# Gated cross attention and mixture of experts on eight cores: the front in another order, rows placed by additions of zero, one context later, one quad's key rows issued by ScalarE

## Chip, cores and metric

The kernel runs on one Trainium2 chip, on all 8 NeuronCores, with the same program and each its own four of 32 batches. The metric is the device time in microseconds of the slowest core, the median over runs.

## What is computed

```python
# x (32, 56, 128), ctx_768 (32, 1500, 96), 16 heads of 8, 8 experts, 512 hidden
x = x + tanh(g_xattn) * xattn(layernorm(x), ctx_768, ctx_768, ...)
x = x + tanh(g_ffn) * moe(layernorm(x), ...)

def xattn(query, key, value, ...):
    q, k, v = query @ Wq + bq, key @ Wk + bk, value @ Wv + bv     # split in heads
    attn = softmax(einsum('bhqd,bhkd->bhqk', q, k) * SCALE)
    return merge(einsum('bhqk,bhkd->bhqd', attn, v)) @ Wo + bo

def moe(x, ...):                                     # two of eight experts count
    g = softmax(x @ Wg + bg) kept where among the top 2, divided by its sum
    h = gelu(einsum('btd,edh->bteh', x, W1) + b1)    # exact gelu
    return einsum('bte,bted->btd', g, einsum('bteh,ehd->bted', h, W2) + b2)
```

## The kernel before

**Tiling.** A core has four batches of 56 tokens, 224 tokens in two tiles of 112. A context has 1500 keys, as 12 tiles of 125. Keys and values are projected in blocks of four tiles (500 keys), three blocks g to a batch: `("key", b, g)` is one projection into a PSUM bank (L1049), `("value", b, g)` four products of a tile each (L1091). 16 heads times 56 queries are 896 columns, in two halves of 448.

**Maxes.** The softmax's shift is the largest score of a row. A max job (L1069) multiplies the masked queries q_h, 128 rows at a time, with a block of keys, and VectorE reduces the bank (L790). Batch 0 has six max jobs of two row tiles for its first half, then nine of one tile for its second. After the last of a half VectorE negates the maxes (L801), transposes them and (batch 0) copies them in four pieces of one partition into q_quad's last row, so that the score product subtracts them: `place_row`, L818. ScalarE does that for later batches (L661).

**Scores in three parts.** For accuracy a key is kept as a high part key_h, which ScalarE makes (L646, batches 0 and 1), a full copy key_full (L654) and a low part key_l, which POOL makes by subtraction (L551). `keys` takes per quad of heads the rows high, low, high. These rows change partitions, so they are copied by DMA: `copy_key_rows`, L441, three DMAs for a quad. SP issues all of them. For batch 0 quads 0 and 1 go block by block (18 DMAs of 62.5 KB), then quads 2 and 3 whole (6 of 187.5 KB). q_quad holds the queries' parts, spread by POOL (L514) from q_mix, which `select_quads` (L1102) makes with ScalarE's two copies (L722 to L727).

**Units.** The loop of the attention runs over 96 units (batch, half n, tile t). Unit u: TensorE's scores into one of three banks (`score_unit`, L1115), ScalarE's exp (L740). The first half (units 0 to 11 of batch 0) needs quads 0 and 1, the second (from unit 12) quads 2 and 3. Unit 4 waits for the key rows of block 1, unit 8 for those of block 2. A score needs the exp of three units before to be done.

**The order.** It is written out by hand. FRONT (L88) is a list of jobs ahead of unit 0, and WORK (L99) has for each batch and unit a string of jobs that come after its scores; TensorE, ScalarE and VectorE walk through both, each with its own part of a job. The letters: m max, r place a row, k key, v value, c round a context (batches 2 and 3 multiply rounded parts, ScalarE L670, POOL L564), w weigh (six units of products with the values, L1137), h a hidden layer of an expert, others for the second half of the layer. Key, value and some other jobs of the loop share the bank misc_ps: each waits until the one before it has been read (`claim`, L1043). FRONT_BANKS gives some of FRONT other banks.

**Ahead of FRONT** TensorE runs six warm-up products, transposes x, projects queries and makes key blocks 0 and 1 (L1257 to L1266). ScalarE issues the loads of key_w and query_w, later (L731) that of batch 2's context into the buffer of batch 0, behind the copy of value (0,2).

## Time and profile before

| | us |
|---|---|
| median of 3 runs | 134.46 |
| runs | 132.67, 134.53, 134.46 |
| the profiled execution | 132.51 |
| its span on core 2, the slowest | 130.7 |
| spans of cores 0 to 7 | 128.9, 129.7, 130.7, 128.5, 130.4, 129.0, 130.5, 129.5 |
| TensorE busy on core 2 | 122.2 (94%) |
| VectorE, ScalarE, POOL busy | 87.6, 88.1, 53.4 |

A span runs from a core's first to its last instruction; the time has in addition what lies around it, 1.8 us here. Times in rows are us from the start of the span, on core 2 where no other is named. PE is TensorE's matmul, DVE VectorE, ACT ScalarE, SPq and ACTq are the DMA queues of SP and ScalarE. A busy TensorE is not TensorE at its peak, as products are pipelined: a product's duration overlaps the next one's, and the chain shows what each adds.

### The profile page before, as it was taken

Reading aid. Unit: us, or ns where it says so; the run is one execution under the profiler, and the core shown is the slowest. Engines: PE = TensorE matmul, PEld = TensorE weight load, DVE = VectorE, ACT = ScalarE, POOL = GpSimd, SP = SyncE. Lnnn points to the kernel's source line nnn. Section 1 sums busy time; section 2 is a strip of 40 time slices with the busy share of each in tenths; the row PEclk is TensorE's granted clock in tenths of the full one; section 3 lists DMA queues with packets and bytes.
Section 4 is the critical chain, followed back from the end, with each engine's and each line's share of the span. In section 5 each row is a group of like instructions: output and inputs, shape, how many; then the busy total and the mean of one; then the engine's idle time right before and its main releaser. Section 6 shows DMA issues by size and latency. Waiting matters only on the chain.

```text
span 130.7 us, 3795 instructions; the slowest of 8 cores (128.5 to 130.7 us)
## 1 busy us (share of the span) xinstructions
PE 122.2 (94%) x1480; PEld 107.7 (82%) x1480; DVE 87.6 (67%) x200; ACT 88.1 (67%) x195; POOL 53.4 (41%) x70
## 2 busy tenths in 40 slices
PE   5899977699999999999999999999999899999980
PEld 5757936679788898988889898889999799999980
DVE  5839978299898887865856892595753476585440
ACT  3258587498889789998879779988666931178000
POOL 5449687028999969685294010005000012200000
PEclk9999999999999999999999999999999999999997
DMA  4992459995999579968949995890000000000000
GB/s 95 207 250 49 99 89 246 216 198 118 207 225 189 161 145 193 225 147 197 311 150 196 238 206 109 218 380 15 0 0 5 0 0 3 5 18 0 0 0 23
DMA packets 5632, 16.77 MB, mean 128 GB/s; under 512 B 1327, under 2 KB 2956, under 8 KB 5614
## 3 DMA queue, kind: packets, MB, share of 16 engines
q1 hardware_dynamic: 5214, 15.68, 50.2%
q10 hardware_dynamic: 400, 0.85, 2.6%
q8 instruction: 12, 0.20, 0.6%
q14 instruction: 6, 0.05, 0.1%
HBM read 7.15 MB, written 0.11 MB: 56 GB/s over the span
## 4 chain that ended last, share of the span: by engine, by line
PE 80%; SPq 5%; DMA 5%; DVE 4%; issue 1%; POOL 1%; ACT 1%; POOLq 0%
PE work_ps L1133 17%; PE pv_ps L1148 16%; PE work_ps L1087 12%; PE work_ps L1220 11%; PE work_ps L1236 11%; PE misc_ps L1098 5%; SPq L444 5%; DMA keys<-key_h 5%; DVE keys L980 2%; PE misc_ps L1064 1%; PE misc_ps L1067 1%; PE misc_ps L1065 1%; POOL key_l L559 1%; PE misc_ps L1160 1%; PE pv_ps L1058 1%
## 5 line engine op out<-in xcount | busy, mean ns | idle before, releaser
L797 DVE TENSOR_REDUCE part_max<-work_ps 128x1 f32<-128x500 f32 (+1 forms) x78 | 51.9, 710 | 18.0 <-PE work_ps L1087 17.5
L740 ACT ACTIVATE prob_all<-work_ps 125x448 f32<-125x448 f32 x96 | 46.9, 548 | 10.4 <-PE work_ps L1133 9.5
L1133 PEld LDWEIGHTS work_ps<-q_quad,keys 97*125 97x125 f32 x192 | 30.7, 187 | 8.8 <-issue 3.5
L1133 PE MATMUL work_ps<-q_quad,keys 97*125 97x224 f32 x192 | 35.2, 283 | 2.5 <-DMA keys<-key_h 1.8
L1087 PE MATMUL work_ps<-key_h,q_h 128*128 128x500 f32 x84 | 30.6, 412 | 0.0
L1148 PE MATMUL pv_ps<-prob_all,val_gelu 125*17 125x112 f32 x768 | 21.5, 260 | 0.0
L1148 PEld LDWEIGHTS pv_ps<-prob_all,val_gelu 125*17 125x17 f32 x768 | 17.4, 97 | 2.7 <-issue 0.8
L559 POOL TENSOR_TENSOR key_l<-key_full,key_h 128x500 fp32r<-128x500 f32 x12 | 15.0, 1260 | 8.0 <-ACT key_full L654 7.5
L1220 PE MATMUL work_ps<-x2T,w 128*128 128x112 f32 x128 | 16.4, 275 | 0.0
L1087 PEld LDWEIGHTS work_ps<-key_h,q_h 128*128 128x128 f32 x84 | 14.2, 191 | 2.2 <-issue 1.3
L1220 PEld LDWEIGHTS work_ps<-x2T,w 128*128 128x128 f32 x128 | 15.3, 192 | 0.0
L499 POOL TENSOR_TENSOR rstd<-var_eps,minus_half 112x1 f32<-112x1 f32 x4 | 2.2, 550 | 24.0 <-DVE var_eps L782 24.0
L1098 PE MATMUL misc_ps<-query_w,ctx_gelu 97*125 97x128 f32 x88 | 11.4, 272 | 0.0
L1098 PEld LDWEIGHTS misc_ps<-query_w,ctx_gelu 97*125 97x125 f32 x88 | 10.6, 187 | 0.2
L532 POOL TENSOR_TENSOR lexp<-euler,logit 112x8 f32<-112x8 f32 x2 | 3.3, 1650 | 15.9 <-DVE logit L881 15.9
L931 DVE SCALAR_TENSOR_TENSOR x_out<-work_ps,gates_all,x_out 112x128 f32<-112x128 f32 x16 | 5.6, 350 | 6.2 <-PE work_ps L1236 5.8
L522 POOL TENSOR_TENSOR q_quad<-q_mix,query_w 96x224 fp32r<-96x224 f32 x16 | 8.5, 559 | 1.1 <-ACT q_mix L725 1.1
L569 POOL TENSOR_TENSOR ctx_l<-ctx_gelu,ctx_h 97x500 fp32r<-97x500 f32 x6 | 7.5, 1256 | 2.1 <-ACT ctx_h L676 2.1
L547 POOL TENSOR_TENSOR key_h<-key_full,zero 128x500 fp32r<-128x500 f32 x6 | 6.1, 1018 | 5.5 <-ACT key_full L654 5.5
L681 ACT ACTIVATE val_gelu<-misc_ps 125x512 f32<-125x512 f32 x11 | 6.6, 600 | 2.5 <-PE misc_ps L1098 2.4
L1236 PE MATMUL work_ps<-w,ctx_gelu 128*112 128x128 f32 x64 | 8.0, 274 | 0.1
L667 ACT ACTIVATE q_quad<-max_rows 1x128 fp32r<-1x128 f32 (+1 forms) x24 | 7.0, 294 | 1.0 <-DVE max_rows L815 0.6
(121 smaller groups left out, 141.9 us busy)
## 6 DMA issues: line engine op xcount, KB each, us to landing
keys<-key_h SPq DMA_DIRECT2D x28, 187.5 KB, 4.0
w<-W_dram SPq DMA_DIRECT2D x8, 512.0 KB, 8.3
keys<-key_l SPq DMA_DIRECT2D x14, 187.5 KB, 4.1
ctx_gelu<-ctxT_dram SPq DMA_DIRECT2D x2, 562.5 KB, 6.6
keys<-key_h SPq DMA_DIRECT2D x12, 62.5 KB, 2.9
ctx_gelu<-ctxT_dram SPq DMA_DIRECT2D x3, 187.5 KB, 4.4
ctx_gelu<-ctxT_dram ACTq DMA_DIRECT2D x1, 562.5 KB, 6.5
keys<-key_l SPq DMA_DIRECT2D x6, 62.5 KB, 2.7
```

The source lines that it names most:

```text
L522: last = nc.gpsimd.tensor_tensor(out=q_quad[b % 2][0:3 * QR, g].rearrange("p (h q) -> p h q", q=NQ), in0=q_mix[:, g:g + 1, tokens].to_broa ...
L559: nc.gpsimd.tensor_tensor(out=key_l[b % 2][:, tiles].rearrange("c t p -> c (t p)"), in0=key_full[:, i % NG], in1=key_h[b % 2][:, tiles].re ...
L569: nc.gpsimd.tensor_tensor(out=ctx_l[:, i % 2], in0=ctxT[b % 2][:, GT * g:GT * g + GT].rearrange("c t p -> c (t p)"), in1=ctx_h[:, i % 2].b ...
L667: last = nc.scalar.activation(row_place(b, n, k), row_block(n, k), ACT.Copy)
L740: nc.scalar.activation(prob_of(u), scores_ps[0:KP, u % SB, 0:HALF], ACT.Exp, scale=SCALE).then_inc(exp_done, 1)
L797: nc.vector.reduce_max(part_max[:, m0:m1, g], max_banks(b, i), AX_X).then_inc(max_reduced, 1)
L1087: last = mm(banks[:, m - m0], q_h[b % 2][:].rearrange("p h q -> p (h q)")[:, m * P:(m + 1) * P], key_h[b % 2][:, GT * g:GT * g + GT], star ...
L1098: last = mm(bank[0:KP, t * D:(t + 1) * D], ctxT[b % 2][:, GT * g + t], wv_rows, start=True, stop=True)
L1133: last = mm(scores_ps[0:KP, u % SB, (g % 2) * QN:(g % 2 + 1) * QN], keys[0:KS, b % 2, g, t], q_quad[b % 2][0:KS, g], start=True, stop=True)
L1148: last = mm(pv_ps[VW * j:VW * j + VC, r * PQ:(r + 1) * PQ], val[b % 2][:, t, J * r + j, :], prob_of(u)[:, j * PQ:(j + 1) * PQ], start=(t = ...
L1220: last = mm(bank[:, sl * TP:(sl + 1) * TP], w1[:, e, sl * P:(sl + 1) * P], x2T[:, t * TP:(t + 1) * TP], start=True, stop=True)
L1236: last = mm(second_bank(k), gelu[t][:, e, sl * TP:(sl + 1) * TP], w2[:, e, sl * D:(sl + 1) * D], start=(sl == 0), stop=(sl == SL - 1))
```

## The change

- **FRONT and its banks**: key (0,1) moves into FRONT. Ahead of FRONT TensorE makes key (0,0) in two halves around the first transpose and no longer has its seventh warm-up product. Value (0,0) comes first, query 1, select and value (0,1) later.
- **WORK**: another order of the same jobs.
- **Loads**: query_w comes in two DMAs, wv in one of its own with its own semaphore.
- **q_quad**: its readiness is told after each half, and a unit waits only for its own half. value_ones stands later on POOL.
- **Rows**: VectorE places them by adding a broadcast zero instead of a copy.
- **Third quad**: ScalarE issues its three key row DMAs of batch 0 after unit 1's exp; SP has only the fourth quad's.
- **Batch 2's context**: ScalarE issues its load after unit 3's exp.
- **Warm-up** products have 192 instead of 208 columns and write into a max bank.

```diff
-    FRONT = [("max", 0, 0), ("query", 1), ("max", 0, 1), ("key", 0, 2), ("max", 0, 2), ("value", 0, 0),
-             ("max", 0, 3), ("select",), ("max", 0, 4), ("value", 0, 1), ("max", 0, 5), ("value", 0, 2),
+    FRONT = [("value", 0, 0), ("max", 0, 0), ("key", 0, 1), ("max", 0, 1), ("query", 1), ("max", 0, 2), ("key", 0, 2),
+             ("max", 0, 3), ("value", 0, 1), ("max", 0, 4), ("select",), ("max", 0, 5), ("value", 0, 2),
              ("key", 1, 0), ("row", 0, 0), ("key", 1, 1)]
-    FRONT_BANKS = {("key", 0, 0): "pv", ("key", 0, 1): "second", ("key", 0, 2): "pv", ("value", 0, 1): "pv",
-                   ("key", 1, 0): "first", ("key", 1, 1): "pv"}
-    WARM, WARM_COLS = 6, 208
+    FRONT_BANKS = {("key", 0, 0): "pv", ("value", 0, 0): "second", ("key", 0, 1): "pv", ("key", 0, 2): "second",
+                   ("value", 0, 1): "pv", ("key", 1, 0): "first", ("key", 1, 1): "pv"}
+    WARM, WARM_COLS = 6, 192
     WORK = [
-        ("mm", "vmm", "m", "", "vmm", "m", "kmm", "", "", "rw", "mmmcc", "v", "m", "m", "cmk", "mmwm", "",
-         "mm", "k", "m", "mrmw", "mm", "", "mk"),
+        ("m", "m", "mvmm", "m", "vm", "m", "", "mkm", "mm", "rc", "wm", "mmvmcm", "", "", "w", "", "mmm", "",
+         "km", "", "mr", "mwc", "mm", "mkm"),
...
-            for quad in range(QUADS // 2, QUADS):
-                copy_key_rows(0, quad, slice(0, KT), k_copied[0][1])
+            copy_key_rows(0, QUADS - 1, slice(0, KT), k_copied[0][1])
...
             act.dma_start(key_w[:], key_in).then_inc(key_w_loaded, 16)
-            act.dma_start(query_w[:], query_in).then_inc(query_w_loaded, 16)
+            first, end = QUERY_AT["wv"]
+            act.dma_start(query_w[:, 0:first], query_in[:, 0:first]).then_inc(query_w_loaded, 16)
+            act.dma_start(query_w[:, first:end], query_in[:, first:end]).then_inc(wv_loaded, 16)
...
+            def third_quad_rows():
+
+                act.wait_ge(k_l_ready, NG)
+                for n, part in enumerate((key_h[0], key_l[0], key_h[0])):
+                    act.dma_start(keys[n * QR:(n + 1) * QR, 0, 2].bitcast(F32), part[2 * QR:3 * QR].bitcast(F32)
+                                  ).then_inc(k_copied[0][1], 16)
...
-                if job == ("value", 0, NG - 1):
-                    act.wait_ge(k_projected, NG)
-                    act.dma_start(ctxT[0][0:KD], ctxT_in[2][0:KD].rearrange("c (t p) -> c t p", p=KP)
-                                  ).then_inc(ctx_loaded[0], 16)
...
+                if u == 3:
+                    act.wait_ge(k_projected, NG)
+                    act.wait_ge(val_done, NG)
+                    act.dma_start(ctxT[0][0:KD], ctxT_in[2][0:KD].rearrange("c (t p) -> c t p", p=KP)
+                                  ).then_inc(ctx_loaded[0], 16)
                 if u == 1:
+                    third_quad_rows()
                     act.wait_ge(later_loaded, 16)
...
                 for k in range(P // RB):
-                    last = nc.vector.tensor_copy(row_place(0, n, k), row_block(n, k))
+                    zeros = zero[RB * k:RB * k + 1].rearrange("p (m c) -> p m c", c=1).to_broadcast([1, MH - n, RB])
+                    last = nc.vector.tensor_tensor(row_place(0, n, k), row_block(n, k), zeros, ALU.add)
...
             pe.wait_ge(key_w_loaded, 16)
+            first_key_half(0)
             transpose_x(0)
-            keep_warm()
+            first_key_half(1)
             project_queries(0)
-            key_job(0, 0)
             transpose_x(1)
-            key_job(0, 1)
```

`first_key_half(n)` is one product of wk_rows with half of block 0's columns; the second tells ScalarE that the block is there. Batches 1 to 3 of WORK are reordered in the same way.

## Rows read from the trace of the kernel before

**Rows 1.** Busy time by stretch: PE, PEld, DVE, ACT, POOL, PEclk, DMA share, GB/s

```profile
17.00:19.00 2.00, 1.30 (x5) 0.29 (x3) 1.70 (x6) 1.76 (x5) 1.36 (x3) 1.00 0.59 80
22.00:26.00 4.00, 2.18 (x17) 1.99 (x17) 1.56 (x3) 1.84 (x5) 0.03 (x1) 1.00 1.01 217
45.00:88.00 43.00, 43.00 (x656) 37.93 (x648) 30.22 (x62) 37.32 (x85) 18.44 (x22) 1.00 0.81 206
```

**Rows 2.** The chain that ended last: start, duration, what

```profile
9.62 1.26 POOL key_l L559
10.90 0.59 SPq L444
...
17.85 6.00 DMA keys<-key_h
```

**Rows 3.** DMA issues, 10.5 to 14.6 and 14.6 to 18.4 us: median to landing last

```profile
keys<-key_h SPq DMA_DIRECT2D x4, 62.5 KB, 2.0
...
ctx_gelu<-ctxT_dram ACTq DMA_DIRECT2D x1, 562.5 KB, 6.5
```

**Rows 4.** The chain on core 4, 17 to 34 us

```profile
26.81 4.24 DMA keys<-key_h
```

**Rows 5.** Timeline of PE: start, duration, group; this is unit 12's scores

```profile
31.52 0.46 PE L1133 MATMUL work_ps<-q_quad,keys 97*125 97x224 f32 x2
```

**Rows 6.** The chain again, on TensorE: what each piece adds

```profile
6.53 0.37 PE pv_ps L1242 x2
...
24.37 0.88 PE misc_ps L1098 x8
25.25 0.45 PE work_ps L1087 x2
...
36.16 0.43 PE work_ps L1133 x4
```

**Rows 7.** Timeline of all engines in the front

```profile
7.20 1.02 PE L1058 MATMUL pv_ps<-ctx_gelu,key_w 97*128 97x500 f32 x2
7.77 0.62 DVE L992 TENSOR_TENSOR q_h<-q_full,query_w 128x448 fp32r<-128x448 f32 x1
7.81 1.38 POOL L508 TENSOR_TENSOR q_h<-q_full,query_w 128x448 fp32r<-128x448 f32 x1 [1.40 <-DVE q_full L987]
...
8.98 0.70 PE L1087 MATMUL work_ps<-key_h,q_h 128*128 128x500 f32 x2
```

**Rows 8.** Timeline of DVE, 9 to 30 us, shapes kept apart

```profile
9.72 7.22 DVE L797 TENSOR_REDUCE part_max<-work_ps 128x2 f32<-128x1000 f32 x6 [1.33 <-PE work_ps L1087]
16.98 0.17 DVE L810 TENSOR_REDUCE neg_max<-part_max 128x4 f32<-128x12 f32 x1
...
17.53 1.28 DVE L822 CAST q_quad<-max_rows 1x128 fp32r<-1x128 f32 x4
```

**Rows 9.** Timeline of ACT from 18 us

```profile
18.88 0.61 ACT L654 ACTIVATE key_full<-pv_ps 128x500 f32<-128x500 f32 x1
...
28.20 1.42 ACT L740 ACTIVATE prob_all<-work_ps 125x448 f32<-125x448 f32 x3
```

**Rows 10.** Groups of DVE by shape: busy, mean ns

```profile
L922 DVE TENSOR_TENSOR x_out<-misc_ps,x 112x128 f32<-112x128 f32 x2 | 0.6, 280 | 0.0
```

**Rows 11.** Timeline of all engines, 14 to 26 us

```profile
15.01 2.12 POOL L522 TENSOR_TENSOR q_quad<-q_mix,query_w 96x224 fp32r<-96x224 f32 x4 [1.08 <-ACT q_mix L725]
...
16.62 0.60 ACT L681 ACTIVATE val_gelu<-misc_ps 125x512 f32<-125x512 f32 x1 [0.73 <-PE misc_ps L1098]
16.63 0.37 ACTq L731 DMA_DIRECT2D ctx_gelu<-ctxT_dram  x1
```

**Rows 12.** POOL's line 508: duration min/median/max in ns, first and last start

```profile
L508 POOL TENSOR_TENSOR q_h<-q_full,query_w x7: 932/941/1376, 7.8 to 52.7; 128x448 fp32r<-128x448 f32 x7
```

**Rows 13.** SP's line 444, 10 to 30 us: issue time min/median/max in ns

```profile
L444 SPq DMA_DIRECT2D keys<-key_h x17: 507/590/1166, 10.9 to 29.7; - x17
```

**Rows 14.** Timeline of SP's queue from 22 us

```profile
23.71 1.80 SPq L444 DMA_DIRECT2D keys<-key_h  x2
```

More of the change, by code:

```diff
@@ L85, in gated_xattn_moe @@
     MAX_JOBS += [[(m, m + 1, g) for g in range(NG) for m in range(MH)] + SECOND_MAX] * (B - 1)
[L88 to L89 removed]
+    FRONT = [("value", 0, 0), ("max", 0, 0), ("key", 0, 1), ("max", 0, 1), ("query", 1), ("max", 0, 2), ("key", 0, 2),
+             ("max", 0, 3), ("value", 0, 1), ("max", 0, 4), ("select",), ("max", 0, 5), ("value", 0, 2),
              ("key", 1, 0), ("row", 0, 0), ("key", 1, 1)]
     KEYS_BY_ACT = 2
[L92 to L94 removed]
+    FRONT_BANKS = {("key", 0, 0): "pv", ("value", 0, 0): "second", ("key", 0, 1): "pv", ("key", 0, 2): "second",
+                   ("value", 0, 1): "pv", ("key", 1, 0): "first", ("key", 1, 1): "pv"}
+    WARM, WARM_COLS = 6, 192
     WORK = [
[L100 to L107 removed]
+        ("m", "m", "mvmm", "m", "vm", "m", "", "mkm", "mm", "rc", "wm", "mmvmcm", "", "", "w", "", "mmm", "",
+         "km", "", "mr", "mwc", "mm", "mkm"),
+        ("", "m", "km", "mrwm", "m", "mcvm", "mm", "wmmm", "", "km", "", "", "mmcvmrm", "", "cwm", "mvmm",
+         "m", "", "kmm", "", "", "rw", "m", "mm"),
+        ("km", "", "w", "mm", "", "vm", "", "", "w", "a", "m", "m", "dm", "w", "p", "m", "mm", "", "vm", "",
+         "r", "wm", "", "vym"),
+        ("", "m", "tm", "wl", "", "mmm", "", "w", "ghr", "", "h", "h", "", "g", "w", "", "gh", "hg", "h", "",
+         "g", "w", "s", "hb")]
     GW = SL * TP
@@ L215, in gated_xattn_moe @@
         query_w_loaded = sem("query_w_loaded")
+        wv_loaded = sem("wv_loaded")
         later_loaded = sem("later_loaded")
@@ L326, in jobs_after @@
             return steps[units[u][0], u % STEPS]
-        order = [("key", 0, 0), ("key", 0, 1)] + FRONT
+        order = [("key", 0, 0)] + FRONT
         for u in range(len(units)):
@@ L521, in spread_quads @@
                 for g in range(QUADS):
-                    last = nc.gpsimd.tensor_tensor(
+                    half = nc.gpsimd.tensor_tensor(
                         out=q_quad[b % 2][0:3 * QR, g].rearrange("p (h q) -> p h q", q=NQ),
@@ L526, in spread_quads @@
                         op=ALU.mult)
-                last.then_inc(q_quad_ready, 1)
+                    if g % 2:
+                        half.then_inc(q_quad_ready, 1)
             def gate_exponentials(t):
@@ L580, in _ @@
             pool.wait_ge(consts_ready, 4)
-            for t in range(TILES):
-                root(0, t)
+            root(0, 0)
+            pool.wait_ge(ln_done[0], 1)
+            root(0, 1)
             pool.wait_ge(query_w_loaded, 16)
-            value_ones(0)
-            value_ones(1)
             pool.wait_ge(q_copied[0], 1)
@@ L593, in _ @@
             split_low(0, 2)
+            value_ones(0)
+            value_ones(1)
             spread_quads(0)
@@ L713, in _ @@
             key_job(0, 0)
-            key_job(0, 1)
-            act.wait_ge(q_projected, 2)
-            nc.scalar.activation(q_full[:, TP:TOK], query_bank(1), ACT.Identity, bias=bq_c
-                                 ).then_inc(q_copied[1], 1)
-            for t in range(TILES):
-                act.wait_ge(q_copied[t], 1)
-            nc.scalar.activation(q_round[:], q_full[:], ACT.Copy).then_inc(q_rounded, 1)
-            for job in FRONT:
+            for job in FRONT:
+                if job == ("query", 1):
+                    act.wait_ge(q_projected, 2)
+                    nc.scalar.activation(q_full[:, TP:TOK], query_bank(1), ACT.Identity, bias=bq_c
+                                         ).then_inc(q_copied[1], 1)
+                    for t in range(TILES):
+                        act.wait_ge(q_copied[t], 1)
+                    nc.scalar.activation(q_round[:], q_full[:], ACT.Copy).then_inc(q_rounded, 1)
                 if job == ("select",):
@@ L1067, in key_job, with first_key_half @@
                     mm(bank[:, 0:CK], wk_h[:], ctx_l[:, i % 2], start=False, stop=True).then_inc(k_projected, 1)
+            def first_key_half(n):
+                half = slice(n * GT // 2, (n + 1) * GT // 2)
+                if n == 0:
+                    claim(("key", 0, 0))
+                    pe.wait_ge(ctx_part[0], 16)
+                    pe.wait_ge(ctx_ones_loaded, 32)
+                last = mm(bank_of(("key", 0, 0))[:, n * CK // 2:(n + 1) * CK // 2], wk_rows, ctxT[0][:, half],
+                          start=True, stop=True)
+                if n == 1:
+                    last.then_inc(k_projected, 1)
             def max_job(b, i):
@@ L1093, in value_job @@
                 if (b, g) == (0, 0):
-                    pe.wait_ge(query_w_loaded, 16)
+                    pe.wait_ge(wv_loaded, 16)
                 if b >= 2 and g == 0:
@@ L1105, in select_quads @@
                 pe.wait_ge(q_split, 1)
-                pe.wait_ge(*read_of(("key", 0, 1)))
+                pe.wait_ge(*read_of(("key", 0, 2)))
                 for g in range(QUADS):
@@ L1241, in keep_warm @@
             def keep_warm():
-                mm(pv_ps[:, 0:WARM_COLS], warm[:, 0:P], warm[:, 0:WARM_COLS], start=True, stop=True)
+                mm(max_ps[:, MB - 1, 0:WARM_COLS], warm[:, 0:P], warm[:, 0:WARM_COLS], start=True, stop=True)
             def transpose_x(t):
```

12 lines of the change are left out of this document (1 added, 11 removed).

## The prediction

> **What bounds the kernel now.** I read the busy time per engine in stretches first. TensorE is busy for all 43 us from 45 to 88 us, but for 1.30 of 2 us around 18 us and for 2.18 of 4 us around 24 us [rows 1]. From 34 us on an edit pays only by work taken off TensorE, and this one takes none off there: WORK holds the same letters in another order. What can be won lies ahead of unit 12, as idle time of TensorE and as work ahead of 18 us.
>
> The chain of waits names the cause of the gap at 24 us. POOL has the first low part at 10.88; SP starts at 10.90 and issues one copy of key rows after another, one each 0.63 us. The twelfth, issued at 17.85, lands 6.00 us later, at 23.85, and unit 4 starts [rows 2]. Such a copy lands in 2.0 us while little else moves, and the 562.5 KB of batch 2's context, which ScalarE issues at 16.63, need 6.5 us in that stretch [rows 3, 11]. Cores that lose less at unit 4 lose it at unit 12: on core 4 the copy issued at 26.81 lands 4.24 us later, and unit 12 starts then, at 31.05 [rows 4]. On core 2 it starts at 31.52 [rows 5]. That start is my yardstick.
>
> **Prices of TensorE's pieces**, from the chain: value job 0.88 and a key job, of about as many columns, the same, max job of two tiles 0.45 (of one 0.23), the scores of a unit 0.22 [rows 6]. A weigh job, of 48 products, I take at 1.27. By these prices the old order has 7.51 us of pieces from unit 4 to unit 12 and takes 31.52 - 23.89 = 7.63, so I stretch by 1.02.
>
> **The front.** Before, block 0's key job stands at 7.20 and the first max job at 8.98, though VectorE has the heads at 8.39; VectorE's six maxes run from 9.72 for 7.22 us [rows 7, 8]. Now block 0's keys are made in halves around the first transpose. Only the first half (0.44) is won ahead of it, and the seventh warm-up product (0.37 [rows 6]) goes. The heads (8.39) then set the first max job; the value job ahead of it runs 7.5 to 8.4. It starts at 8.45, so VectorE starts at 9.2, 0.5 earlier. The later maxes wait for key block 1 (10.6), key block 2 (12.8) and select, which moves behind the fourth max job and runs 13.8 to 14.65; I get 9.2 to 16.55 for the six, a gain of 0.4. Block 0's low part waits on POOL for its product of heads (7.81, 1.38 long [rows 7]), so SP starts at about 10.5, also 0.4 earlier. TensorE ends batch 1's two key jobs at 17.8, and ScalarE has copied them at 19.1 instead of 19.49 [rows 9]. The load that is split costs ScalarE one more issue of about 0.4 at 1.6 us, while it waits for its weights; value_ones moves into POOL's gap ahead of q_quad; both I count at nothing, and without the cover they cost 0.4 and 0.5. The warm-up products are 8% shorter, which I count at nothing: the transposes wait for xn anyway. Should the clock rise later for it, I allow 0.5.
>
> **Rows placed by additions.** The four casts take 1.28 [rows 8]. An addition of 128 elements is nearest to 280 ns [rows 10], so 4 x 0.28 = 1.12, a gain of 0.16. From the negation's start to the first cast there are 0.55 us [rows 8], so rows are placed at 16.6 + 0.55 + 1.12 = 18.3 instead of 18.81. The trace shows what may go wrong: VectorE's product of heads (two SBUF inputs) runs at 7.77 for 0.62, and POOL's product beside it takes 1.376 where its sisters take 0.94 [rows 7, 12]. One waited for the other. The Trainium skill (SBUF — State Buffer, section Who interferes with whom) says that a VectorE instruction with two SBUF inputs and a GpSimd one that reads SBUF lock each other out for whole instructions, and that a cast can do so too. The trace agrees for this pair. What it would do here is rival 3; the sum takes 1.12, since VectorE was the one not held at 7.77.
>
> **ScalarE's issues.** After unit 1's exp ScalarE issues three copies of 187.5 KB. SP's issue of such a copy takes 590 ns [rows 13], two of them 1.80 in the busy stretch [rows 14]; ScalarE's issue of a context takes 0.37 [rows 11]. I take 0.59 + 0.04, the same transfer, so 1.9 us for three, with 0.37 and 0.90 as bounds. Behind them on ScalarE stand the tanh, unit 2's exp, the copy of value (1,0), unit 3's exp and the context's issue. In numbers: exps 0 and 1 start at 19.1 and 19.55 (pitch 0.45 [rows 9]), the issues go 19.6 to 21.5, exp 2 starts at 21.65, the value copy (0.60 [rows 11]) ends at 22.75. TensorE: unit 0 at 18.35, unit 1 at 18.8, unit 2 with "mvmm" 19.25 to 21.05, units 3 and 4 to 21.7. Then the value job behind unit 4 must have misc_ps, which that late copy holds: it waits until 22.8, 1.1 us. This is the new stall, and everything of TensorE's queue stands behind it. From there to unit 12 the new WORK has 7.96 us of pieces: 30.9.
>
> **Does the rest stay hidden?** SP's twelfth copy is issued at 17.45 and lands in 2.0 to 3.8 us, by 21.3, ahead of unit 4. SP's 18 copies for quads 0 and 1 end at 21.9, then three follow instead of six, issued by 23.8, landed by about 28: unit 12 has 3 us in hand. These, the third quad and the context are 1.9 MB from 19.6 on; at 217 GB/s [rows 1] that is 8.8 us, so the context is in by 28.4 to 29.8. ScalarE wants it for the rounding behind unit 9, at about 27.8, and stands until then; the units up to 12 need only exps up to 9, so until about 30 TensorE loses nothing. Past SP's queue the moved issues take nothing: SP next waits for batch 1's low parts.
>
> **The sum.** Unit 12 at 30.9 against 31.52 (core 2) and 31.05 (core 4). By then the new order has done 11.31 us of pieces since unit 0 and the old one 10.41: 0.90 x 1.02 = 0.92 more. Core 2 gains 0.62 + 0.92 = 1.5 and core 4 1.1. After it TensorE stays full, as before. The slowest core gives the time, and core 4 had ended 0.4 ahead of core 2, so 1.4 is off. The profiled execution took 132.51 us with a span of 130.7: that becomes 131.1 and 129.3. The runs shown are 132.67, 134.46 and 134.53, with a median of 134.46; the execution lies with the lowest. The same gain off the median is 133.1. I give **131.9 us**, between the two and nearer the profiled one.
>
> **Rivals.**
> 1. *ScalarE issues cheaply*, 0.37 each [rows 11]. For it: its own row. Against: that is another kind of transfer, and SP needs 0.59 for this kind [rows 13]. Then exp 2 starts at 21.0, TensorE waits 0.4 and the gain is 2.1: 131.2.
> 2. *The move gives next to nothing*: ScalarE's issues take 0.90, like SP's slow ones [rows 14], or the context lands a us behind 30. For it: landings of 6.00 and 4.24 us once the queues are full [rows 2, 4]. 0.9 goes again, the gain is 0.5: 132.8. It decides from 0.8 an issue.
> 3. *The additions and POOL lock each other out in turn*, which ends slower. From 15.75 POOL works through q_quad's four products (0.53 each [rows 11]), a product of heads (0.94) and a split (1.26 [rows 2]). If each addition waits for one of them and then lets the next in, they end at 17.6, 18.4, 19.6 and 21.2; unit 0 starts just behind, ScalarE's late copy ends at 25.1 instead of 22.75, and all is 2.35 later: 0.95 lost, 134.2. For it: 1.376 against 0.94. Against: there POOL was held and not VectorE, and once only. It decides from rows placed at about 19.7. The Trainium skill's rule above would make this its outcome if both engines always take turns. If only the first addition waits, as the longest cast may have, 0.3 goes.
>
> **Chances.** The forecast 0.5 (gain 0.7 to 1.9), rival 1 0.2, rival 2 0.17, rival 3 0.13. A measurement of this kernel tells about 2%, 2.7 us, from no change. Faster by more than that: the upper part of rival 1, where the front pays more too, and the part of the forecast in which the median falls on the lower level, 0.25. Slower: the worst part of rival 3, 0.08. Within 2%: 0.67. The range goes from rival 1 with 1.4 more, the front's gain and both stalls at nothing, 129.8, to rival 3, 134.3.
>
> **What would show it.** VectorE's first max at 9.2 and its sixth done near 16.6; placing in 1.1 us (rival 3: over 2.5, single additions over 0.5); unit 0 at 18.3; no scores waiting for key rows at units 4 and 12; three issues by ScalarE from 19.6 with 0.6 each and exp 2 right behind them; a value job waiting 1.1 us at 22; ScalarE idle for the context near 28 and TensorE not. A gap at unit 13 that ends with the context, or any new gap from 34 us on, such as a rounding that waits for batch 3's context, would make the forecast wrong.

## The result and the profile after

| | before | after |
|---|---|---|
| median, us | 133.56 (4 runs beside) | 141.3 |
| runs | 132.42 to 134.53 | 142.85, 139.94, 140.62, 141.97 |
| ratio, 95% interval | | 1.063 [1.044, 1.081] |
| span of core 2 in the profiled execution | 130.7 | 135.7 |
| spans of all cores | 128.5 to 130.7 | 135.7 to 141.0 |

The changed kernel is 6% slower. The forecast was 131.9 with a range to 134.3. In some executions, of either kernel, the cores of a die run longer at a lower granted clock; medians count them and ratios don't, and as the profiled execution (142.85 us) is one of them I read core 2, whose span is among the shortest.

What is said of all cores below was seen on all eight. The timeline of VectorE after, core 2, beside [rows 8], and under it the same stretch in the chain of waits (start, duration, what):

```profile
9.28 7.34 DVE L810 TENSOR_REDUCE part_max<-work_ps 128x2 f32<-128x1000 f32 x6 [0.81 <-PE work_ps L1111]
16.65 0.17 DVE L823 TENSOR_REDUCE neg_max<-part_max 128x4 f32<-128x12 f32 x1
16.86 0.31 DVE L828 STREAM_TRANSPOSE max_rows<-neg_max 128x128 f32<-128x128 f32 x1
17.20 5.66 DVE L836 TENSOR_TENSOR q_quad<-max_rows,zero 1x128 fp32r<-1x128 f32 x4
```

```profile
17.20 0.56 DVE q_quad L836
...
17.77 0.56 DVE q_quad L836
...
18.34 4.22 DVE q_quad L836
...
22.57 0.30 DVE q_quad L836
```

The first max stands at 9.28 and the sixth ends at 16.62: 9.2 and 16.55 were forecast. Then the four additions take 5.66 us where 1.12 was forecast, and nearly all of it is the third, 4.22. On the eight cores the first three take 5.34 to 5.36. What POOL does meanwhile, in its timeline on the same core:

```profile
16.01 2.17 POOL L522 TENSOR_TENSOR q_quad<-q_mix,query_w 96x224 fp32r<-96x224 f32 x4 [0.80 <-ACT q_mix L736]
18.14 0.98 POOL L508 TENSOR_TENSOR q_h<-q_full,query_w 128x448 fp32r<-128x448 f32 x1
19.09 2.43 POOL L560 TENSOR_TENSOR key_l<-key_full,key_h 128x500 fp32r<-128x500 f32 x2
21.48 0.93 POOL L508 TENSOR_TENSOR q_h<-q_full,query_w 128x448 fp32r<-128x448 f32 x1
```

From 16.01 to 22.41 POOL has no idle time. The third addition ends 0.15 us after that run does, while POOL's own products keep their length (0.93 and 0.98 against 0.94 [rows 12]). TensorE, by its timeline and by the busy time in stretches (columns as in [rows 1]):

```profile
23.00 0.73 PE L1156 MATMUL work_ps<-q_quad,keys 97*125 97x224 f32 x2 [5.07 <-DVE q_quad L836]
...
28.51 1.14 PE L1122 MATMUL misc_ps<-query_w,ctx_gelu 97*125 97x128 f32 x8 [0.28 <-ACT val_gelu L692]
...
37.74 1.08 PE L1111 MATMUL work_ps<-key_h,q_h 128*128 128x500 f32 x2 [1.32 <-DVE part_max L810]
```

```profile
18.00:22.00 4.00, 0.00 (x0) 0.00 (x0) 3.99 (x2) 1.16 (x3) 4.00 (x5) 0.71 0.43 103
22.00:26.00 4.00, 3.00 (x11) 2.77 (x12) 2.30 (x5) 1.09 (x2) 0.41 (x1) 0.50 0.81 175
26.00:30.00 4.00, 3.72 (x27) 3.38 (x26) 2.51 (x5) 2.31 (x6) 0.00 (x0) 0.94 0.90 206
...
45.00:88.00 43.00, 43.00 (x634) 37.99 (x623) 31.10 (x62) 37.34 (x87) 24.69 (x27) 1.00 0.79 190
```

TensorE stands still for 5 us, its granted clock falls while it does (0.71 in the first stretch), and in the next one it works at 0.50, 1.2 GHz instead of 2.4. From 45 to 88 us it is as full as before. ScalarE's issues of the third quad, on the timeline of its queue:

```profile
24.62 0.59 ACTq L678 DMA_DIRECT2D keys<-key_h  x1
25.25 1.27 ACTq L678 DMA_DIRECT2D keys<-key_l  x1
26.55 0.73 ACTq L678 DMA_DIRECT2D keys<-key_h  x1
```

They take 2.59 us, 2.7 with the pauses between, against the 1.9 forecast (2.3 to 2.8 on the eight cores). So three things differ from the forecast at first sight: the placing, the clock after it and the price of the issues. Whether the third quad and the late context cost more behind them can't be read here, since the hold covers it.

### The profile page after: what moved, and what is told of

Read it like the earlier page. It is cut to its first block, busy times and chain, and to the rows that moved or that the text cites. A ratio compares the mean times of both kernels' runs of the same rounds, so it can differ in the third digit from the quotient of the medians.

```text
span 141.0 us, 3798 instructions; the slowest of 8 cores (135.7 to 141.0 us)
## 1 busy us (share of the span) xinstructions
PE 128.6 (91%) x1480; PEld 114.1 (81%) x1480; DVE 93.2 (66%) x200; ACT 88.3 (63%) x195; POOL 53.3 (38%) x70
## 4 chain that ended last, share of the span: by engine, by line
PE 81%; DVE 11%; DMA 3%; SPq 1%; issue 1%
PE work_ps L1156 16%; PE pv_ps L1171 14%; PE work_ps L1111 14%; PE work_ps L1243 10%; PE work_ps L1259 10%; DVE q_quad L836 6%; PE misc_ps L1122 6%; DVE part_max L810 4%; DMA ctx_gelu<-ctxT_dram 3%; PE pv_ps L1088 1%; PE work_ps L1122 1%; PE misc_ps L1076 1%; PE misc_ps L1079 1%; PE misc_ps L1077 1%; PE misc_ps L1183 1%
## 5 line engine op out<-in xcount | busy, mean ns | idle before, releaser
L1156 PE MATMUL work_ps<-q_quad,keys 97*125 97x224 f32 x192 | 34.4, 290 | 5.1 <-DVE q_quad L836 5.1
L1111 PE MATMUL work_ps<-key_h,q_h 128*128 128x500 f32 x84 | 33.6, 447 | 1.4 <-DVE part_max L810 1.3
L1171 PE MATMUL pv_ps<-prob_all,val_gelu 125*17 125x112 f32 x768 | 22.5, 268 | 0.0
L1171 PEld LDWEIGHTS pv_ps<-prob_all,val_gelu 125*17 125x17 f32 x768 | 18.3, 100 | 2.3 <-ACT prob_all L747 0.4
L1111 PEld LDWEIGHTS work_ps<-key_h,q_h 128*128 128x128 f32 x84 | 15.6, 204 | 4.6 <-DVE part_max L810 2.4
L836 DVE TENSOR_TENSOR q_quad<-max_rows,zero 1x128 fp32r<-1x128 f32 (+1 forms) x8 | 8.1, 1014 | 0.1
L953 DVE TENSOR_TENSOR ctx_gelu<-work_ps,later 128x448 f32<-128x448 f32 x8 | 5.0, 624 | 4.8 <-PE work_ps L1243 4.8
L508 POOL TENSOR_TENSOR q_h<-q_full,query_w 128x448 fp32r<-128x448 f32 x7 | 6.9, 993 | 2.7 <-DVE q_full L1001 2.7
## 6 DMA issues: line engine op xcount, KB each, us to landing
keys<-key_h SPq DMA_DIRECT2D x26, 187.5 KB, 3.9
keys<-key_l SPq DMA_DIRECT2D x13, 187.5 KB, 3.9
ctx_gelu<-ctxT_dram SPq DMA_DIRECT2D x2, 562.5 KB, 6.8
keys<-key_h SPq DMA_DIRECT2D x12, 62.5 KB, 2.0
ctx_gelu<-ctxT_dram SPq DMA_DIRECT2D x3, 187.5 KB, 4.8
ctx_gelu<-ctxT_dram ACTq DMA_DIRECT2D x1, 562.5 KB, 4.4
keys<-key_l SPq DMA_DIRECT2D x6, 62.5 KB, 2.0
```

What stands on the lines that cost most here:

```text
L836: last = nc.vector.tensor_tensor(row_place(0, n, k), row_block(n, k), zeros, ALU.add)
L1111: last = mm(banks[:, m - m0], q_h[b % 2][:].rearrange("p h q -> p (h q)")[:, m * P:(m + 1) * P], key_h[b % 2][:, GT * g:GT * g + GT], star ...
L1156: last = mm(scores_ps[0:KP, u % SB, (g % 2) * QN:(g % 2 + 1) * QN], keys[0:KS, b % 2, g, t], q_quad[b % 2][0:KS, g], start=True, stop=True)
L1171: last = mm(pv_ps[VW * j:VW * j + VC, r * PQ:(r + 1) * PQ], val[b % 2][:, t, J * r + j, :], prob_of(u)[:, j * PQ:(j + 1) * PQ], start=(t = ...
```

## The experiments

In the texts written ahead of the runs "adds" are the additions and "placing" the four operations that put row 0 into q_quad. A ratio is that to the kernel before, run beside it on the same chip, with its 95% interval. None of these kernels leaves out a part of the computation. Two of them have no ratio.

### The additions, or POOL beside them?

**e1: the changed kernel with the copies back.**

```diff
-                    last = nc.vector.tensor_tensor(row_place(0, n, k), row_block(n, k), zeros, ALU.add)
+                    last = nc.vector.tensor_copy(row_place(0, n, k), row_block(n, k))
```

> The changed kernel with the four rows of each half placed by copies, as before; all else stays changed. Theory A (ports): VectorE's instruction shares its second way into SBUF with POOL, and POOL's run of nine products from 16 to 22.4 us (q_quad, heads, two low parts, heads) lets nothing in. A copy of 128 elements held POOL off in the kernel before, its first one took 581 ns, so it needs the shared ports too: then the copies also wait for the end of POOL's run, placing takes 4 to 5.6 us and the time stays at 139 to 141. Theory B (the addition itself is slow, or is the only form that waits): the copies take 1.3 us, unit 0 starts 4.3 us earlier, and the time falls by at least 4.3 us, with the clock's part by some 7, to 133 to 135.

138.72 us (4 runs, beside 132.79), ratio 1.046 [1.038, 1.055]. Copies are held just as long. VectorE on core 0, and its chain there:

```profile
17.08 5.43 DVE L835 CAST q_quad<-max_rows 1x128 fp32r<-1x128 f32 x4
```

```profile
18.10 4.17 DVE q_quad L835
```

So what holds VectorE isn't that it adds. POOL's run in this kernel goes from 15.89 to 22.18 without a pause. I had expected 139 to 141; the kernel is a little faster than that, and the reason is in the second half, whose four copies, of 96 elements each, are not held. Core 0, beside POOL's subtraction that runs from 32.93 to 34.19:

```profile
33.89 1.03 DVE L835 CAST q_quad<-max_rows 1x96 fp32r<-1x96 f32 x4
```

**e2: the kernel before with the additions alone.**

```diff
-                    last = nc.vector.tensor_copy(row_place(0, n, k), row_block(n, k))
+                    last = nc.vector.tensor_tensor(row_place(0, n, k), row_block(n, k), zeros, ALU.add)
```

> The kernel before with nothing changed but the placing of rows by additions. There POOL works until 18.03 and has nothing from 18.03 to 18.67, so theory A: the first addition waits until 18.03, as the first copy did, the others fit into POOL's pause at 0.29 each, placing takes 1.4 to 1.7 us instead of 1.28, and the time is within 0.5 us of before. If two of the four fall behind 18.67, VectorE waits for POOL's two low parts, until 22, and the time is 3 us over before. Theory B (the addition itself is slow): placing takes some 5.6 us here as well and the time is 4 us or more over before.

134.52 us (4 runs, beside 132.79), ratio 1.014 [1.002, 1.025]. The four additions take 2.53 us on core 0 where the casts took 1.28 [rows 8] and I had expected 1.4 to 1.7. POOL in this kernel, core 0:

```profile
16.78 0.94 POOL L508 TENSOR_TENSOR q_h<-q_full,query_w 128x448 fp32r<-128x448 f32 x1
18.36 2.51 POOL L559 TENSOR_TENSOR key_l<-key_full,key_h 128x500 fp32r<-128x500 f32 x2 [0.64 <-ACT key_full L654]
```

POOL has a pause from 17.72 to 18.36, in which it waits for ScalarE's copy of a key block. The kernel before has the same pause of 0.64 us, from 18.03 to 18.67 on core 2. Of its four casts, 1.28 us together from 17.53, the first takes 581 ns, so that it ends at 18.11, just behind POOL's product, and the others 220 to 222, in the pause. In e2 the first addition takes 0.65 us, the next two 0.28 each, and the fourth, begun at 18.48 beside POOL's first subtraction, 1.27: it gets in between the two subtractions, though POOL doesn't pause there.

The new order has select later, and with it POOL's products of q_quad, which start at 16.01 instead of 15.01, and the first of batch 1's key blocks is copied at 18.20 instead of 18.53. POOL then no longer waits for it: the pause is gone, and with it the place where VectorE got in. value_ones has no part in that, as POOL idles for 0.80 us behind it.

**e4: the changed kernel, with that pause put back by hand.**

```diff
             spread_quads(0)
+            pool.wait_ge(rows_placed, 1)
             spread_heads(1, 0)
```

> The changed kernel, additions and all, with one more wait: POOL starts its product of heads behind q_quad only when the rows are placed. Theory A: POOL's run ends at 18.2 us, so the third addition waits about 0.5 us instead of 4.2, placing takes 1.7 us, unit 0 starts at 19 and the clock holds; POOL's low parts of batch 1 come later by less than 0.8 us, which nobody waits for yet. A wait added makes the kernel 5 to 7 us faster, 133 to 136. Theory B: placing stays at 5.6 us, POOL is later by 4, and the time is 140 or more.

135.68 us (4 runs, beside 132.79), ratio 1.017 [1.007, 1.027]: one wait more, and the kernel is some 6 us faster than the changed one. Core 0's VectorE and POOL:

```profile
16.95 1.72 DVE L837 TENSOR_TENSOR q_quad<-max_rows,zero 1x128 fp32r<-1x128 f32 x4
```

```profile
18.74 0.94 POOL L508 TENSOR_TENSOR q_h<-q_full,query_w 128x448 fp32r<-128x448 f32 x1 [0.83 <-DVE q_quad L837]
```

The first two additions still take 0.55 each, beside the products of q_quad; the third and the fourth, with POOL waiting, 0.28 and 0.30. The 0.28 of [rows 10] was the right price of an addition that stands alone.

**e3: the changed kernel, row 0 placed by a maximum over one element.** The value is the same; the instruction is a reduction.

```diff
-                    last = nc.vector.tensor_tensor(row_place(0, n, k), row_block(n, k), zeros, ALU.add)
+                    last = nc.vector.tensor_reduce(row_place(0, n, k), row_block(n, k).rearrange(
+                        "p m (c a) -> p m c a", a=1), AX_X, ALU.max)
```

> The changed kernel with rows placed by a maximum over an axis of one element: the same values, one SBUF input, and no copy. Theory A: a reduction doesn't need the shared ports, all four take about 0.25 each while POOL runs, placing ends 1.0 to 1.2 us after it starts, unit 0 starts at 18.3 and the clock doesn't fall at 20 us; time 132 to 134. The Trainium skill (SBUF — State Buffer, section Who interferes with whom) says that tensor_reduce never contends. Theory B (a slow write of one partition of rounded numbers): the reductions take as long as the additions, 5.6 us, and the time stays at 140.

136.53 us (4 runs, 133.91 to 138.25, beside 132.79); no ratio. The 132 to 134 that I expected is reached by one run alone. The placing is cured; core 0's VectorE and POOL:

```profile
17.09 1.16 DVE L835 TENSOR_REDUCE q_quad<-max_rows 1x128 fp32r<-1x128 f32 x4
```

```profile
17.98 0.94 POOL L508 TENSOR_TENSOR q_h<-q_full,query_w 128x448 fp32r<-128x448 f32 x1
18.88 2.47 POOL L560 TENSOR_TENSOR key_l<-key_full,key_h 128x500 fp32r<-128x500 f32 x2
```

It takes 1.16 us on all eight cores, with POOL working through as in the changed kernel. The trace agrees here with the Trainium skill (SBUF — State Buffer, section Who interferes with whom), by which a reduction never contends with GpSimd on this chip. The kernel is still slower than the one before, so placing isn't all: the value job waits for ScalarE on all eight cores (0.65 to 1.41 us), and unit 8 for key rows on seven (0.26 to 2.02). On core 3 the eighteenth copy of key rows, of 62.5 KB, is issued at 22.43 and lands 6.34 us later, and the DMA engines are busy throughout (columns as in [rows 1]):

```profile
22.00:24.00 2.00, 0.73 (x7) 0.55 (x6) 1.27 (x3) 1.63 (x5) 0.54 (x1) 1.00 0.98 225
24.00:26.00 2.00, 2.00 (x17) 1.88 (x16) 1.05 (x2) 1.64 (x4) 0.00 (x0) 1.00 1.02 226
26.00:28.00 2.00, 1.10 (x4) 0.25 (x2) 1.81 (x5) 1.70 (x4) 0.00 (x0) 1.00 0.99 219
```

### The clock

**e8: the changed kernel, with sixteen warm-up products in TensorE's wait for unit 0.**

```diff
+                    if u == 0:
+                        pe.wait_ge(max_reduced, FIRST_PAIRS)
+                        for i in range(16):
+                            keep_warm()
                     pe.wait_ge(rows_placed, 2 * b + n + 1)
```

> The changed kernel as it is, additions included, with 16 more warm-up products ahead of unit 0's wait for the rows (they write a bank that is free). TensorE then works for 5 us of the wait instead of standing. If the clock that falls to 0.5 after the wait costs what its rows suggest (on core 2, from 20 to 27 us pieces take 0.39 and 0.45 instead of 0.22 and 0.23), placing stays at 5.65 us, the granted clock stays at 1.0 from 18 to 30 us, and the time falls by 2 to 3 us below the changed kernel's 141.3 median, to 138 to 139. If the clock is no part of it, the time stays.

140.61 us (4 runs, beside 133.61), ratio 1.058 [1.052, 1.064]. The clock is held (core 2: the products, 32 instructions for sixteen products, unit 0, and the stretch in which the changed kernel had 0.50):

```profile
18.30 5.44 PE L1269 MATMUL work_ps<-prob_all 128*128 128x192 f32 x32 [0.52 <-ACT key_full L658]
23.44 0.51 PE L1160 MATMUL work_ps<-q_quad,keys 97*125 97x224 f32 x2
```

```profile
22.00:26.00 4.00, 4.00 (x29) 3.87 (x28) 2.47 (x5) 1.00 (x2) 0.26 (x1) 1.00 0.81 176
```

I had expected 138 to 139; it gains 0.7 us, and the intervals of the two ratios overlap. The trace has two reasons. Unit 0 stands behind the products in TensorE's queue and starts at 23.44 instead of 23.00. And at full pace TensorE meets ScalarE's issues sooner: the value job waits 0.70 us on this core instead of 0.28. From unit 0 to unit 5 it takes 5.55 us against 6.71 in the changed kernel, so the clock did cost 1.16 us there; the half clock had covered part of the wait for ScalarE.

### The third quad and the context

**e5: e3, with the first transpose ahead of both halves of the first key job**, so that the transpose doesn't wait for the context's load on cores where that is late.

```diff
-            first_key_half(0)
             transpose_x(0)
+            first_key_half(0)
             first_key_half(1)
```

> The changed kernel with rows placed by one-element maxima (as in e3_reduces) and one product moved: the first transpose of x comes ahead of both halves of block 0's keys, not between them. Theory C (the front waits for a load): the first half stands in front of the transpose and waits for block 0's context and ones, which land at 5.4 to 6.4 us by core; where they land late, or TensorE's products still take twice as long, the whole front is up to 1.7 us late. Then this kernel has VectorE's first max at 9.3 to 9.7 on every core, no core at 11, and its median is 1 us below e3_reduces (136.5), 135.0 to 135.8, with less spread. Theory D (the late cores of the changed kernel come from the clock alone): the late first maxes stay on some cores and the median stays within 0.5 of e3_reduces.

135.39 us (4 runs, beside 133.61), ratio 1.010 [1.002, 1.018]. I take it as the base of the next ones. Its unit 8 waits for key rows for 0.28, 0.30 and 1.40 us on cores 4, 3 and 5 and on no other, but cores 0 and 7 have their first max at 11.2 and 11.1, which theory C had excluded; more on that below.

**e6: e3 with the third quad's copies issued by SP again, the context still late.**

```diff
-            copy_key_rows(0, QUADS - 1, slice(0, KT), k_copied[0][1])
+            for quad in range(QUADS // 2, QUADS):
+                copy_key_rows(0, quad, slice(0, KT), k_copied[0][1])
...
-                    third_quad_rows()
```

> e3_reduces with the third quad's copies of key rows issued by SP again, behind the 18 of quads 0 and 1; batch 2's context still late. Theory E (the moved copies compete): in e3_reduces ScalarE's three copies and the context run beside SP's, SP's eighteenth lands 6.65 us after its issue and unit 8 waits 1.9 us on core 7, and ScalarE's 1.9 us of issues hold unit 2's exp. Without them both waits go: no wait of a score for key rows at units 4 and 8, no wait of a value job for val_gelu at 22 us, and the median falls by 2 to 3 us, to 133.5 to 134.5. A wait at unit 12 may come, as SP's last copy is issued at about 25.5 and lands by 30, ahead of unit 12 at 29.5 to 30: up to 0.5 us. Rival (the late context alone fills the queues): unit 8 waits as before, only the value job's wait goes, and the gain is 1 us or less.

137.36 us (4 runs, 134.79 to 137.58, beside 133.61); no ratio. The 133.5 to 134.5 that I expected isn't reached. The value job no longer waits, as the rival said, but key rows come late on every core but one: at unit 8 on cores 1, 2, 3, 4 and 6, by 1.45 to 2.77 us, and at unit 12 on cores 0, 2 and 5, by 2.33 to 2.73. On core 7 unit 12 waits 2.12 us for POOL's q_quad.

**e7: the kernel before, with batch 2's context issued behind unit 3's exp, and nothing else.**

```diff
-                if job == ("value", 0, NG - 1):
+                if u == 3:
                     act.wait_ge(k_projected, NG)
+                    act.wait_ge(val_done, NG)
                     act.dma_start(ctxT[0][0:KD], ctxT_in[2][0:KD].rearrange("c (t p) -> c t p", p=KP)
```

> The kernel before with nothing changed but the place of the load of batch 2's context: behind unit 3's exp. If it was that load that made the copies land 6.0 us after their issue, unit 4 no longer waits for key rows (0.2 to 1.8 us by core before) and its copies land in 2 to 3 us. Unit 12 still waits for the last of SP's 24 copies, issued at 26.2 and landing by 30, so the time gains 0 to 0.8 us: 132.0 to 132.8 against 132.8. Rival: the load is merely moved onto the copies of quads 2 and 3 and unit 12 waits longer, 0 to 1 us slower.

137.59 us (5 runs, beside 133.61), ratio 1.037 [1.032, 1.041]. This single edit costs 3.7% in the old kernel, where I had expected something between 0.8 us won and 1 us lost. Unit 4 no longer waits (its cause in [rows 2] was indeed the context), and unit 12 pays for it, by 2.44 to 5.22 us on all eight cores. TensorE and the chain on core 0:

```profile
33.77 0.76 PE L1134 MATMUL work_ps<-q_quad,keys 97*125 97x224 f32 x2 [4.25 <-DMA keys<-key_h]
```

```profile
22.14 1.62 SPq L444
...
25.13 1.38 SPq L444
...
27.49 6.23 DMA keys<-key_h
```

The context's 562.5 KB now fall on the copies of quads 2 and 3. SP's issues slow from 0.59 to up to 1.62 us, the copy issued at 27.49 lands 6.23 us later, and behind the 4.25 us of TensorE's wait its pieces take 0.45 and 0.39 us instead of 0.23 and 0.22 until about 38 us (granted clock 0.50 from 34 to 38).

**e11: e5 with the context issued where it was**, behind the copy of value (0,2); ScalarE still issues the third quad.

```diff
+                if job == ("value", 0, NG - 1):
                     act.wait_ge(k_projected, NG)
...
-                if u == 3:
```

> e5_transpose_first with batch 2's context loaded where the kernel before has it, behind the copy of value (0,2), at about 16.5 us; ScalarE still issues the third quad's copies. Theory E (any place for the context between 16 and 30 us makes some key rows late): now unit 4 waits 0.5 to 2 us again, units 8 and 12 less than in e5 (1.4), ScalarE doesn't stand for the context at its first rounding; the median is within 1 us of e5's 135.4. Rival (the late context is the loss): no wait worth a us anywhere and 133.5 or less.

134.4 us (10 runs, beside 133.83), ratio 1.012 [1.007, 1.017]. Unit 4 waits for key rows again (0.56 to 1.62 us on seven cores) and unit 8 on most of them (up to 1.89). Against e5's 1.010 the place of the context makes no difference, though in e7 it cost 3.7%. The two parts seem to belong together: once ScalarE has issued the third quad (19.4 to 21.9 in e11, on the six cores whose front isn't late), a late context has less left to hold up. That reason is argued, not shown.

**e9 and e10.** e9 is e5 with warm-up products of 208 columns as before. e10 is e9 with the third quad issued by SP and the context behind unit 8, with the roundings that need it moved to units 14 and 16.

```diff
-    WARM, WARM_COLS = 6, 192
+    WARM, WARM_COLS = 6, 208
```

```diff
-                if u == 3:
+                if u == 8:
                     act.wait_ge(k_projected, NG)
```

> e5_transpose_first (one-element maxima, transpose ahead of the key halves) with the warm-up products 208 columns wide again instead of 192, and nothing else. In the kernels with the old front VectorE's first max starts by 10.04 us on all 24 cores profiled; with the new front 11 of 56 cores have it at 10.8 to 12.2, as TensorE's products take twice their time until about 10 us there. Theory D (shorter warm-up lets the clock rise later on some cores): with 208 columns no core is later than 10.1, and the median goes from 135.4 to 134.2 to 134.8. Rival (what counts is the seventh product that went, or chance): late cores stay, one in five, and the median stays within 0.5.

> A try for a kernel that is faster than both. One-element maxima, transpose first, 208 columns, the third quad's copies back on SP, and batch 2's context not behind unit 3's exp but behind unit 8's; the first two roundings of it move from units 9 and 11 to 14 and 16. If copies of key rows and the context fill the same queues between 16 and 30 us, and no place there is free (theory E), then outside of it all waits for key rows shrink: unit 4 and 8 wait for nothing, unit 12 at most 1 us (SP's last copy issued at 25.5 lands by 29.5), no value job waits at 22 us. Time 131.5 to 133, against 132.8 to 133.6 of the kernel before. Rival: the copies of 187.5 KB alone take so long that unit 12 still waits over 2 us: 134 or more.

e9: 136.63 us (4 runs, 134.47 to 137.7, beside 133.83), ratio 1.013 [0.999, 1.027], no different from e5; core 7 has its first max at 11.52, so late cores stay, against theory D. e10: 141.49 us (5 runs), ratio 1.057 [1.045, 1.069], where I had expected 131.5 to 133. My hope was that the context clears the copies. It doesn't: unit 12 waits for key rows on all eight cores, 1.79 to 5.27 us, the clock falls behind that, and a key job then waits 1.9 us for its rounded context on every core. Core 1:

```profile
36.05 1.60 PE L1156 MATMUL work_ps<-q_quad,keys 97*125 97x224 f32 x6 [5.27 <-DMA keys<-key_h]
43.20 0.49 PE L1079 MATMUL misc_ps<-ctx_l,wk_h 97*128 97x500 f32 x1 [0.51 <-POOL ctx_l L571]
51.77 0.50 PE L1079 MATMUL misc_ps<-ctx_l,wk_h 97*128 97x500 f32 x1 [1.88 <-POOL ctx_l L571]
```

### What remains: the front alone

**e12: the new order and nothing of the rest.** e11 with the third quad back on SP and 208 columns; row 0 is placed by maxima over one element.

> The new front alone: the front's new order, with the transpose of the first tile ahead of both key halves, row 0 placed by maxima over one element (which GpSimd's run does not hold up), 208-column warm-up products, and batch 2's context and the third quad's key rows both back where the kernel before has them (the context load right after the last value half, the third quad's copies issued by SyncE). Nothing of the computation is left out. Theory of three costs (placing, late copies, cores whose first maxima come late): all three are gone, so what is left is the earlier start. The same with ScalarE issuing the third quad measured 134.4, with waits of 0.6 to 1.6 us for the first batch's later key rows at unit 4 and of 0.5 to 1.9 us at unit 8; with ScalarE free the value job no longer waits, and unit 4 and unit 8 wait no longer than in the kernel before. I expect 132.5 to 134 beside 133.7, within 1% of the kernel before. Rival: the order of the jobs itself costs something behind the front that none of the three explains; then the time is above 135 with no wait at units 0, 4, 8 or 12 longer than in the kernel before.

132.51 us (12 runs, two of them 150.28 and 151.04, beside 133.14), ratio 0.996 [0.993, 1.000]: the one version that isn't slower, by 0.4%, at the edge of what so many runs can tell. Spans are 127.8, 129.3, 127.6, 128.7, 127.8, 128.7, 128.2 and 130.6. Core 2, whose unit 12 starts at 30.64 by the chain:

```profile
18.71 0.45 PE work_ps L1155 x2
...
30.64 0.65 PE work_ps L1155 x6
```

Unit 12's forecast was 30.9, with a stall at ScalarE that e12 doesn't have; core 2's span falls by 3.1 us, the longest by only 0.1. By TensorE's timeline unit 12 starts 1.04 us earlier there than before (30.48 for 31.52); where the rest of the 3.1 comes from I haven't read. Two cores keep the gain back. Core 7 waits for key rows at unit 4, and core 1's TensorE works at half pace through the front (core 1, and core 0 for comparison):

```profile
23.89 0.48 PE L1155 MATMUL work_ps<-q_quad,keys 97*125 97x224 f32 x2 [1.84 <-DMA keys<-key_h]
```

```profile
3.56 2.28 PE L1264 MATMUL work_ps<-prob_all 128*128 128x208 f32 x6
5.95 0.42 PE L1270 MATMUL misc_ps<-key_w,xn 112*128 112x112 f32 x1
6.68 2.01 PE L1087 MATMUL pv_ps<-ctx_gelu,key_w 97*128 97x250 f32 x4 [0.30 <-DMA ctx_gelu<-ctxT_dram]
```

```profile
3.55 1.55 PE L1264 MATMUL work_ps<-prob_all 128*128 128x208 f32 x6
5.95 0.29 PE L1270 MATMUL misc_ps<-key_w,xn 112*128 112x112 f32 x1 [0.84 <-DVE xn L799]
6.07 1.08 PE L1087 MATMUL pv_ps<-ctx_gelu,key_w 97*128 97x250 f32 x4
```

The slow warm-up isn't what sets core 1 apart. Cores 3, 6 and 7 run all of it as slowly, and so do six of the eight cores of the kernel before; but there the key halves already take 1.20 to 1.33 us, and here 2.01. Every core runs its first products at half pace and comes to full pace later, on most between about 4.2 and 7.5 us, on core 1 only at about 10. Such a late core has its first max at 10.8 us or later instead of 8.9 to 10.1. In the profiles of the eleven kernels with the new front it is 15 of 88 cores: 13 of 64 with 192 columns, 2 of 24 with 208. In the three with the old front it is none of 24, the latest at 10.04. So with the new front TensorE sometimes comes to full pace late, and a time that is the slowest core's feels one such core.

## Why the prediction was wrong

On core 2 the loss has exact places. e12 has the same order without the three other edits (and with wider warm-up products and the first transpose ahead of both key halves), so its unit starts are near what the changed kernel should have had. The starts are those of TensorE's timeline.

| | e12, core 2 | after, core 2 | lost there |
|---|---|---|---|
| unit 0 | 18.71 | 23.00 | 4.29 |
| unit 5 | 23.24 | 29.71 | 2.18 |
| unit 11 | 28.23 | 34.70 | 0.00 |
| unit 12 | 30.48 | 38.65 | 1.70 |
| span | 127.6 | 135.7 | 8.17 by unit 12, 8.1 at the end |

- **The front** was right on core 2: first max 9.28 against 9.2, sixth done 16.62 against 16.55, SP's first issue 10.50 against 10.5.
- **Rows placed by additions** is the step that failed: "the sum takes 1.12, since VectorE was the one not held at 7.77". It took 5.66. The 280 ns of [rows 10] are the price of an addition with POOL idle (0.28 and 0.30 in e4). One overlap, at 7.77, was read as a rule of who waits. There VectorE had begun first; at the placing POOL has, and in the new order it works on without a pause. This gives the 4.29 of the table: 5.66 against e12's 1.16, less the 0.2 by which this front was earlier. The prediction counted with the later select, and never asked what it does to POOL's pause from 18.03 to 18.67.
- **Rival 3**, given 0.13, had the right pair of engines, the right side and the wrong size; its signs (placing over 2.5, single additions over 0.5) came. It let additions in in turn and ended them at 21.2; the third was passed over at three ends of POOL's products, and they ended at 22.86. It had 2.9 us lost at the placing and 2.35 at unit 12; the table has 4.29 and 8.17.
- **The clock behind the wait** was in no step. The granted clock is 0.50 from 22 to 26 us, and together with the next point this is the 2.18 of the table: with the clock held (e8) 1.16 of it goes, and 1.02 stays.
- **ScalarE's issues** were mis-sized: 2.7 us against 1.9, which is my upper bound of 0.90 for each, though a single one, that of key_l, costs 1.27. In e5, where placing is cured, the three take 1.9 to 3.0 us by core, and the value job waits 0.46 to 1.58 us on all eight cores, against the 1.1 forecast, so the mechanism was right.
- **"Does the rest stay hidden?"** was answered with yes, from bytes by GB/s. Unit 8 waited for key rows on seven of eight cores in e3 (0.26 to 2.02 us). The rate was about right (219 to 226 GB/s in e3, core 3, with the DMA engines busy from 22 to 28 us); what failed is that a total was priced, and no copy by what is under way beside it. The copy that unit 8 waits for lands 5.44 to 6.66 us after its issue (e3, cores 0, 3, 5 and 7), where the prediction had 2.0 to 3.8 for one of this size, and SP's issues stretch, to 1.75 us instead of 0.59. "Unit 12 has 3 us in hand" looked at the last copy alone, and nothing at unit 8's.
- **The second half's additions** (34.1 to 36.6 us) were not costed at all. They take 2.54 us against 1.02 in e12, again beside POOL, and with them TensorE waits 1.32 for a max: the 1.70 of the table. e1, where copies take 1.03, shows it: from unit 11 to 12 it takes 2.25 us on core 2, as e12 does, against 3.95. The last addition, the subtraction of POOL beside it, and POOL's next products, which follow at once:

```profile
35.38 1.21 DVE q_quad L836
```

```profile
35.21 1.26 POOL L570 TENSOR_TENSOR ctx_l<-ctx_gelu,ctx_h 97x500 fp32r<-97x500 f32 x1
36.44 2.14 POOL L522 TENSOR_TENSOR q_quad<-q_mix,query_w 96x224 fp32r<-96x224 f32 x4
```

- **The warm-up** was a thing "which I count at nothing", with 0.5 for a later clock. The new front has cores whose first max is late, at 10.8 to 12.2 us. That it is the warm-up isn't shown: 208 columns gave 2 of 24 against 13 of 64, too few to tell, and the seventh product was never put back.

Against the kernel before, by the ratios: the placing of the first half is worth 4.6 points (1.063 to e4's 1.017), the third quad by ScalarE together with the narrower warm-up products 1.6 (e12's 0.996 to e11's 1.012, whose intervals lie apart; the narrower products alone, e5 against e9, show nothing), the front's order -0.4 (e12). The late context costs 3.7% alone and nothing beside the third quad's move.

Left open: when VectorE gets in between two of POOL's instructions that follow at once. The first two additions did (0.56 each, about one product of q_quad), and so did e2's fourth (1.27) and the second half's last (1.21); the third was passed over at three such places. Open too is why copies of 96 elements aren't held and copies of 128 are, and what brings TensorE to full pace so late on some cores, where the profile's column of the granted clock says 1.00 throughout.

## To carry to other kernels

Before a VectorE operation on the critical path is placed beside POOL, list POOL's instructions around it and look for a pause: with one the operation costs its own 0.28 us, without one it waited for one instruction of POOL or for four, and a reordering upstream can close the pause. A reduction over one element does a small copy's work without that risk. A transfer that is moved later meets other transfers there: price it by the landings and the issue times of the stretch it moves into, with all that is under way there, and check every unit that waits on a copy, not only the last.

## What was not expected of the hardware

- A VectorE operation of 128 elements was held for 4.22 us (an addition) and 4.17 us (a copy) by a chain of POOL's tensor operations, through three boundaries between them, while POOL's operations kept their time. Rule and trace agree on the pair of engines (the Trainium skill, SBUF — State Buffer, section Who interferes with whom, by which the later one is blocked for a whole instruction); the length was here that of the run, not of one instruction, while e2's fourth addition (1.27 us) waited for one alone.
- Four copies of 96 elements took 0.25 us each beside POOL's tensor operations (e1, second half, all cores), where copies of 128 elements were held; with POOL idle those of 128 took less, 0.22.
- An issue of the same 187.5 KB copy cost ScalarE 0.59, 0.73 and 1.27 us in one row of three, and SP between 0.59 and 1.62 (e7, core 0).
- Under a granted clock shown as 1.00, TensorE runs its first products at about half pace on every core. On the late ones it does so until about 10 us (e12, core 1: the key halves 2.01 us against 1.08 on core 0; the changed kernel, core 4, and e5, core 0: the value job behind them 1.94 against 1.05).
